# Cross attention: four heads' negative maxima turned in one matmul, masking moved from TensorE to GpSimd, outputs applied two chunks behind

## The diff under test

Three things in cross attention. `neg_parts` is laid out so that one transpose of 108 columns turns the maxima of four heads at once (twelve rows, of which ScalarE copies all twelve into each head's operand; the rows of ones in the keys are ones only for the own head's three, made by two GpSimd selects). The identity matmul that hid keys in the keys x queries product is dropped; GpSimd zeroes those entries of `probs` in place after the exponentials, behind the first step of the next `split_neg`; the identity matmul of the maxima covers 99 instead of 124 columns. `probs` has three slots instead of two, and `apply` comes two chunks behind its scores instead of one; for that, the copy of the outputs by ScalarE stands one chunk later.

```diff
     def clear_ones(self, pool):
-        self.nc.gpsimd.memset(self.ones[:, :], 1.0).then_inc(self.cleared, 1)
+        nc, cleared = self.nc, Chain(pool, self.cleared)
+        cleared.begin(self.CONSTANTS - 3)
+        cleared(nc.gpsimd.memset(self.ones[:, :, :], 1.0))
+        cleared(nc.gpsimd.affine_select(out=self.ones[:, :, :], in_=self.ones[:, :, :], compare_op=ALU.is_ge, fill=0.0,
+                                        base=0, pattern=[[-3, FOUR], [0, CHUNK_COLUMNS]], channel_multiplier=1))
+        cleared(nc.gpsimd.affine_select(out=self.ones[:, :, :], in_=self.ones[:, :, :], compare_op=ALU.is_ge, fill=0.0,
+                                        base=2, pattern=[[3, FOUR], [0, CHUNK_COLUMNS]], channel_multiplier=-1))
...
+                def exponentials_done(r, g):
+                    pool.wait_ge(probs_ready, FOUR * (GROUP_CHUNKS * r + CHUNKS * (g + 1)))
+                def mask_probs(r, g):
+                    view = probs[:, CHUNKS - 1, :, HIDES_AT // TILE * SEQ:FOUR_Q]
+                    nc.gpsimd.affine_select(out=view, in_=view, compare_op=ALU.is_ge, fill=0.0, base=REACH,
+                                            pattern=[[0, FOUR], [1, SEQ]], channel_multiplier=-1).then_inc(masked, 1)
+                def split_neg(r, g, mask_of=None):
+                    if mask_of:
+                        exponentials_done(*mask_of)
                     pool.wait_ge(neg_ready, GROUPS * r + g + 1)
                     after(pool, neg_parts_ready, GROUPS * r + g)
                     if not number(r) or r >= 1:
                         pool.wait_ge(neg_turned, GROUPS * (r - 1) + g + 1)
                     at = slice(FOUR * g, FOUR * (g + 1))
-                    chain(plain(neg_parts[:, at, 0], neg_max[:, at]))
-                    chain(nc.gpsimd.tensor_tensor(out=neg_rest[:, :], in0=neg_max[:, at], in1=neg_parts[:, at, 0],
-                                                  op=ALU.subtract))
-                    chain(plain(neg_parts[:, at, 1], neg_rest[:, :]))
-                    nc.gpsimd.tensor_tensor(out=neg_parts[:, at, 2], in0=neg_rest[:, :], in1=neg_parts[:, at, 1],
+                    part = neg_parts[:, g, STACK:ROWS].rearrange("q (h n) -> q n h", n=3)
+                    high = plain(part[:, 0], neg_max[:, at])
+                    if mask_of:
+                        high.then_inc(pool_chain_sem, 1)
+                        mask_probs(*mask_of)
+                        chain.settle()
+                    else:
+                        chain(high)
+                    chain(nc.gpsimd.tensor_tensor(out=neg_rest[:, :], in0=neg_max[:, at], in1=part[:, 0], op=ALU.subtract))
+                    chain(plain(part[:, 1], neg_rest[:, :]))
+                    nc.gpsimd.tensor_tensor(out=part[:, 2], in0=neg_rest[:, :], in1=part[:, 1],
                                             op=ALU.subtract).then_inc(neg_parts_ready, 1)
...
+                        if g:
+                            mask_of = (b, g - 1)
+                        else:
+                            mask_of = (b - 1, GROUPS - 1) if not number(b) or b >= 1 else None
                         if not last_group or following:
-                            split_neg(b + 1 if last_group else b, (g + 1) % GROUPS)
+                            split_neg(b + 1 if last_group else b, (g + 1) % GROUPS, mask_of)
+                        else:
+                            exponentials_done(*mask_of)
+                            mask_probs(*mask_of)
...
                     nc.scalar.activation(query_op[NEG_ROW:ROWS, FOUR * g:FOUR * (g + 1), :],
-                                         turn_ps[:, :].bitcast(BF16)[NEG_ROW:ROWS, 0:FOUR * SEQ]
-                                         .rearrange("r (h q) -> r h q", h=FOUR), ACT.Copy).then_inc(turn_free, 1)
+                                         turn_ps[:, :].bitcast(BF16)[NEG_ROW:ROWS, 0:SEQ].unsqueeze(1)
+                                         .to_broadcast([NEG_ROWS, FOUR, SEQ]), ACT.Copy).then_inc(turn_free, 1)
...
                     if i == 0:
-                        after(act, applied, GROUP_CHUNKS * b + CHUNKS * g + c - 1
-                              if not number(b) or GROUP_CHUNKS * b + CHUNKS * g + c >= 1 else 0)
-                    nc.scalar.activation(probs[:, (CHUNKS * g + c) % 2, i, :], prob_ps[0:LAST, i % 2, 0:FOUR_Q], ACT.Exp,
+                        k = GROUP_CHUNKS * b + CHUNKS * g + c
+                        after(act, applied, max(k - SLOTS + 1, 0) if number(k) else k - SLOTS + 1)
+                    nc.scalar.activation(probs[:, c, i, :], prob_ps[0:LAST, i % 2, 0:FOUR_Q], ACT.Exp,
                                          scale=SCALE).then_inc(probs_ready, 1)
...
-                            if (g, c) == (0, 0) and (not number(b) or b >= 1):
+                            if (g, c) == (0, 1) and (not number(b) or b >= 1):
...
-                    for i in range(FOUR):
-                        last = nc.tensor.transpose(bank[NEG_ROW:ROWS, i * SEQ:(i + 1) * SEQ],
-                                                   neg_parts[:, FOUR * g + i, :], ident_bf[0:SEQ, 0:SEQ])
-                    last.then_inc(neg_turned, 1)
+                    nc.tensor.transpose(bank[0:ROWS, 0:SEQ], neg_parts[:, g, :],
+                                        ident_bf[0:SEQ, 0:SEQ]).then_inc(neg_turned, 1)
...
                         if c == CHUNKS - 1:
-                            last = nc.tensor.matmul(max_ps[0:SEQ, 2 * pair + i, HIDES_AT:LAST_CHUNK],
-                                                    ident_bf[0:SEQ, 0:SEQ], hides_q[:, :], start=False, stop=True)
+                            last = nc.tensor.matmul(max_ps[0:SEQ, 2 * pair + i, HIDES_AT + REACH + 1:LAST_CHUNK],
+                                                    ident_bf[0:SEQ, 0:SEQ], hides_q[:, REACH + 1:LAST], start=False,
+                                                    stop=True)
...
                     for n in range(FOUR):
-                        t = FOUR * c + n
-                        target = prob_ps[0:FULL, i % 2, n * SEQ:(n + 1) * SEQ]
-                        if t == TILES - 1:
-                            nc.tensor.matmul(target, ident_bf[0:LAST, 0:FULL], hides_bf[:, :], start=True, stop=False)
-                        last = nc.tensor.matmul(target, key_op[g][:, c, i, n * TILE:n * TILE + FULL],
-                                                query_op[:, FOUR * g + i, :], start=(t < TILES - 1), stop=True)
+                        last = nc.tensor.matmul(prob_ps[0:FULL, i % 2, n * SEQ:(n + 1) * SEQ], key_op[g][:, c, i, n * TILE:n * TILE + FULL],
+                                                query_op[:, FOUR * g + i, :], start=True, stop=True)
...
+                    if c == CHUNKS - 1:
+                        pe.wait_ge(masked, GROUPS * r + g + 1)
...
                 def apply_before(b, g, c):
-                    if c:
-                        apply(b, g, c - 1)
+                    if c == CHUNKS - 1:
+                        apply(b, g, 0)
                     elif g:
-                        apply(b, g - 1, CHUNKS - 1)
+                        apply(b, g - 1, c + 1)
                     elif not number(b) or b >= 1:
-                        apply(b - 1, GROUPS - 1, CHUNKS - 1)
+                        apply(b - 1, GROUPS - 1, c + 1)
...
-                apply(LAST_ROW, GROUPS - 1, CHUNKS - 1)
+                for c in range(1, CHUNKS):
+                    apply(LAST_ROW, GROUPS - 1, c)
```

More of the change, by code:

```diff
@@ L83, in __call__, with settle @@
         instruction.then_inc(self.sem, 1)
+        self.engine.wait_ge(self.sem, self.origin + self.n)
+    def settle(self):
+        self.n += 1
         self.engine.wait_ge(self.sem, self.origin + self.n)
@@ L174 @@
     PART_RUNS = ((0, 3), (3, 2), (5, 1))
-    CONSTANTS = 9
+    NEG_ROWS = 3 * FOUR
+    CONSTANTS = 10
     def __init__(self, nc, stack, x_tokens, ctx, parts_dram):
@@ L179, in __init__ @@
         self.x_tokens, self.ctx, self.parts_dram = x_tokens, ctx, parts_dram
-        groups, chunks, rows, value = HEADS // FOUR, CHUNKS, self.STACK + 3, HD + 1
+        groups, chunks, rows, value = HEADS // FOUR, CHUNKS, self.STACK + self.NEG_ROWS, HD + 1
         self.keys = [self.sbuf(f"keys{p}", [LAST, TILES, DIM]) for p in range(2)]
@@ L185, in __init__ @@
         self.hides = self.sbuf("hides", [LAST, SEQ])
-        self.hides_bf = self.sbuf("hides_bf", [LAST, SEQ], BF16)
         self.hides_q = self.sbuf("hides_q", [SEQ, LAST], BF16)
@@ L189, in __init__ @@
         self.zeros = self.sbuf("zeros", [128, 1])
-        self.ones = self.sbuf("ones", [rows - self.STACK, FOUR * CHUNK_COLUMNS], BF16)
+        self.ones = self.sbuf("ones", [self.NEG_ROWS, FOUR, CHUNK_COLUMNS], BF16)
         self.cleared = self.sem("cleared")
@@ L203, in clear_small @@
                                         base=reach, pattern=[[1, SEQ]], channel_multiplier=-1))
-        cleared(nc.gpsimd.tensor_scalar(self.hides_bf[:, :], self.hides[:, :], NEG, None, ALU.mult))
```

(27 more changed lines are left out.)

## The computation

```python
qi = jnp.arange(Sq)[:, None] + (Sk - Sq)          # Sq = 100, Sk = 1444
ki = jnp.arange(Sk)[None, :]
scores = jnp.einsum('bhqd,bhkd->bhqk', qh, kh) / math.sqrt(hd)
scores = jnp.where(causal[None, None], scores, -10000.0)   # causal = ki <= qi
attn = jax.nn.softmax(scores, axis=-1)
out = jnp.einsum('bhqk,bhkd->bhqd', attn, vh)
x = _layernorm(x + out, axis=-1)
```

## Where the time went without the edit

| | before |
|---|---|
| median of 3 runs | 3279.97 us (3279.86 to 3283.99) |
| the profiled execution: time, span | 3281.82 us, 3280.1 us |
| mean granted TensorE clock | 0.967 |
| busy in the span: TensorE, VectorE, ScalarE, GpSimd | 92%, 70%, 52%, 43% |
| first and last `neg_max` of cross attention | 1883.9 us, 3019.1 us |

### One profiled run, no edit

One profiled execution on the slowest core, in us unless ns is written; L12 is line 12 of the kernel. 1 busy time (PEld: TensorE's weight loads), 2 busy tenths in 40 slices (PEclk: granted clock), 3 DMA queues, 4 the chain that ended last, 5 costly groups with the idle time before them and its releaser, 6 DMA issues. The chain is left out here.

```text
span 3280.1 us, 101588 instructions
## 1 busy us (share of the span) xinstructions
PE 3030.1 (92%) x36269; PEld 2087.1 (64%) x36288; DVE 2286.1 (70%) x3920; ACT 1707.7 (52%) x3314; POOL 1403.3 (43%) x2163
## 2 busy tenths in 40 slices
PE   6999799989979999997999799999999999999798
PEld 5777455555545565555777567777777777777455
DVE  4666687888874555554555578888888888887466
ACT  3555465556531111111555367777777777777443
POOL 3444576677650000000434444544445444453465
PEclk9999799999989999997999899999999999999899
DMA  5000277777762000005100057777777777775010
GB/s 129 0 0 1 74 198 202 200 192 202 203 187 81 13 13 13 8 7 119 27 0 0 3 133 179 180 171 177 180 173 176 180 174 172 180 180 128 31 51 30
DMA packets 207303, 358.20 MB, mean 109 GB/s; under 512 B 36472, under 2 KB 162600, under 8 KB 199500
## 3 DMA queue, kind: packets, MB, share of 16 engines
q1 hardware_dynamic: 205884, 355.48, 44.4%
q10 hardware_dynamic: 1296, 1.12, 0.1%
HBM read 264.72 MB, written 85.07 MB: 107 GB/s over the span
## 5 line engine op out<-in xcount | busy, mean ns | idle before, releaser
L2788 DVE TENSOR_REDUCE cross_part_max<-cross_max_ps 100x2 f32<-100x960 f32 (+1 forms) x768 | 867.8, 1158 | 155.9 <-PE cross_max_ps L2691 89.7
L2601 ACT ACTIVATE cross_probs<-cross_prob_ps 124x400 f32<-124x400 f32 x1536 | 735.8, 504 | 255.3 <-PE cross_prob_ps L2706 228.1
L2706 PE MATMUL cross_prob_ps<-cross_query_op,cross_key_op 99*128 99x100 bf16 x6144 | 545.2, 209 | 6.8 <-ACT cross_probs L2601 1.6
L2706 PEld LDWEIGHTS cross_prob_ps<-cross_query_op,cross_key_op 99*128 99x128 bf16 x6144 | 376.0, 97 | 219.0 <-ACT cross_probs L2601 107.3
L2687 PE MATMUL cross_max_ps<-cross_key_op,cross_query_op 96*100 96x480 bf16 (+1 forms) x1536 | 463.6, 374 | 2.2 <-DVE cross_part_max L2788 2.1
L2722 PE MATMUL cross_out_ps<-cross_probs,cross_values 120*32 120x100 f32 x12288 | 344.6, 252 | 19.2 <-ACT cross_out_t L2608 16.1
L1059 ACT ACTIVATE moe_tanh_g<-moe_gate_ps 128x512 f32<-128x512 f32 (+1 forms) x112 | 61.8, 552 | 464.5 <-PE moe_up_ps L1112 464.5
L2722 PEld LDWEIGHTS cross_out_ps<-cross_probs,cross_values 120*32 120x32 f32 x12288 | 260.1, 110 | 52.3 <-issue 22.4
L774 DVE TENSOR_REDUCE attn_row_max<-attn_score_ps 100x8 f32<-100x800 f32 x128 | 127.1, 993 | 200.6 <-PE attn_score_ps L614 198.7
L1936 POOL TENSOR_TENSOR memory_parts<-memory_rest,memory_zeros 128x1464 bf16<-128x1464 f32 x63 | 166.6, 2644 | 189.5 <-DVE memory_rest L2172 189.5
L1046 POOL TENSOR_TENSOR moe_rstd<-moe_var_eps,shared_minus_half 128x4 f32<-128x4 f32 x7 | 7.1, 1010 | 536.5 <-DVE moe_var_eps L1264 536.5
(11 more groups left out here) (258 smaller groups left out, 6173.3 us busy)
## 6 DMA issues: line engine op xcount, KB each, us to landing
cross_key_op<-key_parts SPq DMA_DIRECT2D x384, 183.0 KB, 2.8
key_parts<-memory_parts SPq DMA_DIRECT2D x567, 122.0 KB
cross_key_op<-key_parts SPq DMA_DIRECT2D x384, 122.0 KB, 2.7
memory_keys<-in_ctx SPq DMA_DIRECT2D x32, 1320.0 KB
cross_keys<-in_ctx SPq DMA_DIRECT2D x32, 1320.0 KB
cross_key_op<-key_parts SPq DMA_DIRECT2D x384, 61.0 KB, 3.3
memory_keys<-in_ctx SPq DMA_DIRECT2D x32, 124.0 KB
cross_keys<-in_ctx SPq DMA_DIRECT2D x32, 124.0 KB
```

The costliest lines, as they stand in the source:

```text
L2601: nc.scalar.activation(probs[:, (CHUNKS * g + c) % 2, i, :], prob_ps[0:LAST, i % 2, 0:FOUR_Q], ACT.Exp, scale=SCALE).then_inc(probs_ready, 1)
L2706: last = nc.tensor.matmul(target, key_op[g][:, c, i, n * TILE:n * TILE + FULL], query_op[:, FOUR * g + i, :], start=(t < TILES - 1), stop= ...
L2788: nc.vector.tensor_reduce(part_max[:, h:h + 2, c], max_ps[0:SEQ, 2 * pair:2 * pair + 2, 0:chunk_width(c)], AX.X, ALU.max).then_inc(max_tak ...
```

## A guess before measuring

The prediction took TensorE, busy 39.34 of 40 us, to bound cross attention until VectorE (33.75) holds it. Savings of 2.2 us a row over 31 rows gave 3280 - 68 + 9 + 1, so 3222 us, range 3204 to 3252.

## Measured

The edit saved 0.95% of the run time.

The changed kernel takes 3249.81 us, the median of 4 runs (3246.13 to 3253.36), against 3280.08 us before (median of 4 runs, 3279.86 to 3283.99): a ratio of 0.9905, with a 95% interval of 0.9888 to 0.9922. That is 30 us less.

A forecast was written before the change was run, and what follows sets the result against it.

The forecast's parts named there:

- The transposes: one in place of four saves 0.3 us, 1.25 us a row.: In TensorE's stream in cross attention, one transpose of the maxima replaces four: 0.3 us saved, four times a row, 1.25 us.
- The hidden keys and the 25 columns: 0.75 + 0.2 us a row.: On TensorE, sixteen dropped identity matmuls save 0.75 us a row; 25 fewer columns in sixteen maxima matmuls save 0.2 us.
- VectorE: 0.3 us a row off.: In two of four groups an earlier TensorE meets score banks not yet reduced: 0.3 us a row lost, 9 us altogether.
- "The later copy of the outputs meets TensorE at the same distance as before.": In cross attention, the output copy placed later was claimed to meet TensorE at an unchanged distance; no cost was counted.
- The select of GpSimd: 0.5 us, about 1 us to spare, off the path.: GpSimd's 124x400 mask in cross attention takes an estimated 0.5 us, with about 1 us to spare, off the path.
- the way to 3290 us that the prediction named: GpSimd's select or the split behind it reaches TensorE 2.5 us late each row, giving about 3290 us; chance of slower 0.04.
- Setup and end: 1 to 2 us.: The longer setup and the serial mask at the very end were claimed to cost some 1 to 2 us.

## Afterwards

### Why the prediction was right, and where it was too large

The prediction was 3222 us, in a range of 3204 to 3252; measured were 3249.81. The direction and the place were right, the size was twice too large: 58 us forecast, 30 measured. That the result lies in the range, 2 us from its slow end, is owed to the width of the range and not to the sum.

**The main cause of the 30 us is that TensorE, which sets the pace of cross attention, got shorter work in every batch row.** A row went from 35.65 to 34.48 us, and the stage (from the first to the last negative maximum) from 1135.2 to 1098.2, 37.0 us less. Parts put in or taken out alone show the shares of the 1.17 us a row: applying the outputs two chunks behind, alone, took 0.14 off (2.3 us of the stage), the mask on GpSimd with the shorter maxima matmul another 0.65 (21.4 us), and the single transpose the last 0.38 (13.3 us). The two selects that the single transpose needs ahead of the stage gave 4 to 8 us back.

- *The transposes: one in place of four saves 0.3 us, 1.25 us a row.* This was the term most out of size. It saved 0.19 us, 0.77 a row (0.54 us to 0.35 between the scores around it). The prediction priced TensorE's stream as if nothing else bounded this place. But the next scores need a bank that ScalarE's exponential, 0.50 us long, must first have read; from the scores of head 2 to those of the next head 0 are never less than 0.94 us. With three equal transposes in place of one the stage took 1098.3 us, the same: 0.12 us there are a wait, and the last of the saved matmuls were worth nothing.
- *The hidden keys and the 25 columns: 0.75 + 0.2 us a row.* The price of a matmul was right, and the same bound took the rest. Between the starts of the scores, head by head, a last chunk saves 0.07, 0.05 and 0.07 us in its first three heads (0.05 for the matmul, and 0.02 for the columns where a pair of maxima stands there). In the fourth head it saves 0.05 where a unit follows, in two groups of a row. In the other two it is 0.02 us longer, as TensorE then waits for the exponential: 0.95 us from head 2 to the next head 0. With the waits named below taken out that is 0.24 us in two groups and 0.17 in two, 0.81 a row.
- *VectorE: 0.3 us a row off.* Right in size: 0.27 us, where the moments of the row before stand ahead of a reduction; it is one group of a row, where two were expected.
- *"The later copy of the outputs meets TensorE at the same distance as before."* Wrong. ScalarE's copies take the same time and TensorE comes earlier, so the wait grew from 0.52 to 0.69 us; with four transposes in the changed kernel it was 0.50. With this copy put ahead of another and the moments put one chunk later, and no work taken out, the kernel took 3229.07 us, 21 us less: so these two waits held back two thirds as much as the change brought.
- *The select of GpSimd: 0.5 us, about 1 us to spare, off the path.* Right: 0.545 us on average, 0.9 to 1.2 us to spare. It is the distance of two chunks that keeps it there, standing as it does behind the wait for the next maxima: with the outputs one chunk behind the kernel took 3498.63 us. So the way to 3290 us that the prediction named, a select that comes too late, did not happen.
- *Setup and end: 1 to 2 us.* Too small. Two selects of 1.83 us stood ahead of one that TensorE waits for, and self attention became 3.3 us longer; 0.7 us more fell between the stages. From this setup to the first negative maximum of cross attention three kernels without the selects took 319.6 to 320.9 us and five with them 325.0 to 328.0: 4 to 8 us. In the changed kernel the granted clock was at its lower level for 3.4 us behind this wait. At the very end of cross attention the mask cost another 0.7 us (0.77 us from the last exponential to the outputs, 0.05 before). A further 1.0 us ahead of all this is no effect of the change.

The sum in the prediction's form: 0.77 + 0.81 - 0.24 - 0.17 = 1.17 us a row (0.24 being the 0.27 less the 0.03 that were lost before, 0.17 the longer wait for the copied outputs), where 2.2 - 0.3 = 1.9 was forecast. Times the 31.75 rows between the first and the last negative maximum it is the 37 us measured. What the first two terms lack to 2.2 is the bound of the exponential: 0.12 us in each of four places and 0.07 in each of two, 0.6 us a row, for which the prediction had no term.

The pace itself was priced well. The Trainium skill, on the page "TensorE: Matmul & The Clock Gate", section "Wait — 56ns, not 53.3ns?", has a matmul of N columns take N divided by 2.4 GHz and about 2.5 ns more from start to start at the full clock; for 100 columns that is an estimate of 44 ns. By that, the trace agrees: three score matmuls follow each other in 0.14 us, each with its own weight load. The same page's section "Back-to-back issue gap" has about 81 ns for a stream with weight loads at 128 columns. This trace, at 0.18 to 0.19 us for four matmuls of 100 columns (46 ns each), shows less, and the measurement decides.

### What to carry to other kernels

A matmul taken out of a full TensorE stream is worth its start-to-start distance only where no other engine is just behind. Before pricing it, add up the shortest loop through the place: scores, exponential, the bank free again. Where TensorE's own work between two uses of the bank is only 0.1 us longer than that loop, 0.1 us is all that can be won there. Then look for engines whose bunches of small work stood just in time: they become waits when the pace rises, and moving them (a copy ahead of a copy, the moments one chunk later) brought two thirds as much again as the change itself. And look at what the setup stands ahead of: the single transpose took 13.3 us off the stage and only 5 off the kernel, as its two selects made TensorE wait in the stage before.

### What was not expected of the hardware

- A memset of 12 x 1952 took as long as one of 3 x 1952 (1.715 us both), so on GpSimd four times the partitions cost nothing. The columns did: a select of 12 x 1952 took 1.83 us, of 124 x 400 0.545 and of 124 x 100 0.27.
- Scores with 108 contraction rows started at the same pace as with 99 (0.18 to 0.19 us for four).
- With the outputs one chunk behind, TensorE stood four times a row for 1.5 to 1.9 us, and every second row had a mean granted clock of 0.89 and not 1.00 (the levels are 1.2 and 2.4 GHz). Rows with 1.00 took 40.67 us, 6.2 more than without these waits; rows with 0.89 took 44.67, 4.0 us more again for the same work and the same waits.
- A wait of 2.63 us in self attention had 3.4 us at the lower level of the clock right behind it (0.51 granted, and 1.00 in the same stretch of the kernel without the wait).
